# Splitting later weight chunks and the normed rows inside the first attention instead of the conditioning stage, and turning its first heads between projections

### Which function is being tuned?

```python
ada = (silu(cond_BD) @ Wada.T + bada).reshape(Bs, 1, 6, Cx)
gamma1, gamma2, scale1, scale2, shift1, shift2 = [ada[:, :, i, :] for i in range(6)]
def attn(xin):
    qkv = (xin @ Wqkv.T + qkv_bias).reshape(Bs, Lx, 3, H, D)      # H = 16, D = 32
    q, k, v = ...
    sm = exp(minimum(scale_mul_log, log(100.0)))
    qn = q / maximum(norm(q, axis=-1), 1e-12) * sm
    kn = k / maximum(norm(k, axis=-1), 1e-12)
    p = softmax(einsum('bhqd,bhkd->bhqk', qn, kn) + attn_bias, axis=-1)
    o = einsum('bhqk,bhkd->bhqd', p, v)
    return o @ Wproj.T + bproj
x = x + attn(_ln(x) * (scale1 + 1.0) + shift1) * gamma1
x = x + (gelu_tanh((_ln(x) * (scale2 + 1.0) + shift2) @ Wfc1.T + bfc1) @ Wfc2.T + bfc2) * gamma2
# then a second attention (sparse mask), a third (RoPE, one kv head) with a gated MLP, and eight small experts
```

### What does the change do?

In conditioning, only the first weight chunk is split; chunks 1 and 2 go to a buffer that outlives the stage. The rope tables and the row statistics keep their work, in another order, and TensorE gets 18 products of no use ahead of the first modulation product, and 8 in place of 11 at the end. The split of `hf` into `hTh` and `hTl`, the splits of chunks 1 and 2 and the exponential of the head scales move into the first attention: `hf` is now split by row tile, so that the projection of a tile waits for its own part only. In the attention, one scaling of all q and k heads becomes one for each head just ahead of its stacking; heads 0 and 1 of group 0 are turned before and after the last projection of group 1; the first two scores go between the turns of heads 2 and 3. For groups 1 to 3 the guess, the first and the second Newton step of the inverse root go to three steps in place of two. The later projections stand two steps later, and the modulation jobs at steps 26, 33 and 38 in place of 24, 36 and 40. `prob` and `PT` hold the same data; `prob` is allocated earlier.

```diff
@@ condition, scalar
+                norm.scalar_row(act)
                 for g in range(len(GROUPS)):
                     act.wait_ge(mod_mm, g + 1)
                     act.activation(rows[:, g, :], pm[g][:], ACT.Copy).then_inc(mod_rows, 1)
-                norm.scalar_row(act)
-                split(0)
-                split(1)
+                act.wait_ge(chunk_in, 16)
+                act.activation(wh[:, 0:GW], stage[:], ACT.Copy).then_inc(chunk_hi, 1)
                 act.wait_ge(mod_read, 2)
                 norm.scalar_values(act)
-                split(2)
-                act.wait_ge(sml_min, 1)
-                act.activation(R.smB[:], R.smB[:], ACT.Exp)
@@ condition, tensor
+                pe.wait_ge(id_done, 1)
+                pe.wait_ge(c32_done, 1)
+                for _ in range(18):
+                    pe.matmul(pm[1][:, 0:256], R.ident[:], R.c32[:].rearrange("p i k c -> p (i k c)"), start=True, stop=True)
+                product(0)
+                norm.tensor_turn(pe, 0)
+                norm.tensor_turn(pe, 1)
+                product(1)
                 pe.wait_ge(cond_in, 2 * 16)
+                sums(0)
+                sums(1)
+                norm.tensor_turn(pe, 2)
+                norm.tensor_turn(pe, 3)
                 pe.wait_ge(chunk_hi, 1)
-                for _ in range(11):
+                for _ in range(8):
                     pe.matmul(pm[0][:], R.identr[:], wh[:, 0:C], start=True, stop=True)
@@ condition, vector (gpsimd's chunk_lo(pool, 0) is gone too)
-                v.wait_ge(chunk_hi, 2)
-                chunk_lo(v, 1)
-                norm.vector_split(v)
-                v.wait_ge(small_in, 3 * 16)
-                v.tensor_scalar_min(R.smB[:], R.smB[:], float(np.log(np.float32(100.0)))).then_inc(sml_min, 1)
...
-                v.wait_ge(chunk_hi, 3)
-                chunk_lo(v, 2)
+                v.wait_ge(chunk_hi, 1)
+                v.tensor_tensor(wl[:, 0:GW], stage[:], f32(wh[:, 0:GW]), ALU.subtract)
@@ attention
-        PROJ_AT = {GS * (hg - 2) + 2 * t + 1: (hg, t) for hg in (2, 3) for t in range(NT)} if is0 else {}
+        PROJ_AT = {GS * (hg - 2) + 2 * t + 3: (hg, t) for hg in (2, 3) for t in range(NT)} if is0 else {}
...
-        MOD_AT = (24, 36, 40) if is0 else (15, 18, 31, 34) if is1 else ()
+        MOD_AT = (26, 33, 38) if is0 else (15, 18, 31, 34) if is1 else ()
...
-        for j in range(4):
+        if is0:
+            START = START[0:7] + [("q", 0, 0), ("k", 0, 0), START[7], ("q", 0, 1), ("k", 0, 1)]
+        for j in range(2 if is0 else 0, 4):
             START += [("q", 0, j), ("k", 0, j)] if is0 else [("q", 0, j)]
@@ attention, tensor
-                        if hg == 3 and t == 0:
-                            pe.wait_ge(w_lo, 2)
+                        if hg == 0:
+                            pe.wait_ge(h_done, t + 1)
+                        elif t == 0:
+                            pe.wait_ge(*((w_lo, 2) if hg == 3 else (chunk_lo, 4 * hg)))
...
                 for job, i in with_banks(START)[0]:
+                    if is0 and job in (("q", 0, 2), ("q", 0, 3)):
+                        scores(job[2] - 2)
                     run(job, i)
...
-                for n in range(AHEAD):
+                for n in range(0 if is0 else AHEAD):
                     scores(n)
@@ attention, scalar
+                def split_chunk(i):
+                    act.wait_ge(R.chunk_in[i - 1], 16)
+                    act.activation(wh[:, i * GW:(i + 1) * GW], R.chunks[:, i - 1, :], ACT.Copy).then_inc(chunk_hi, 1)
...
                 for job, i in with_banks(START)[0]:
+                    if is0 and job == START[0]:
+                        split_chunk(1)
+                    if is0 and job == START[1]:
+                        split_chunk(2)
+                    if is0 and job == START[3]:
+                        act.wait_ge(sml_min, 1)
+                        act.activation(R.smB[:], R.smB[:], ACT.Exp).then_inc(sml_exp, 1)
                     run(job, i)
@@ attention, vector
                     rsqrt_guess(v, *qk_tiles)
-                    qk_newton(0)
...
                         if s == (3 if hg == 1 else 2):
                             qk_guess()
                         if s == (4 if hg == 1 else 3):
+                            qk_newton(0)
+                        if s == (5 if hg == 1 else 4):
                             qk_factors(hg)
...
+                def low_chunk(i, first=0, last=4):
+                    v.wait_ge(chunk_hi, i)
+                    here = slice(first * GW // 4, last * GW // 4)
+                    part = slice(i * GW + here.start, i * GW + here.stop)
+                    v.tensor_tensor(wl[:, part], R.chunks[:, i - 1, here], f32(wh[:, part]),
+                                    ALU.subtract).then_inc(chunk_lo, last - first)
+
                 if is0:
+                    for t in range(NT):
+                        part = slice(t * P, (t + 1) * P)
+                        v.tensor_copy(hTh[:, :, part], R.first_hf[:, :, part])
+                        v.drain()
+                        v.tensor_tensor(hTl[:, :, part], R.first_hf[:, :, part], f32(hTh[:, :, part]),
+                                        ALU.subtract).then_inc(h_done, 1)
+                    low_chunk(1)
+                    v.wait_ge(R.small_in, 3 * 16)
+                    v.tensor_scalar_min(R.smB[:], R.smB[:], float(np.log(np.float32(100.0)))).then_inc(sml_min, 1)
                     v.wait_ge(small_in, 16)
                     for t in range(NT):
                         v.wait_ge(raw_done, t + 1)
...
                         qk_norms(t, 1)
+                        if t < NT - 1:
+                            low_chunk(2, (0, 1, 3)[t], (1, 3, 4)[t])
                     qk_guess()
+                    qk_newton(0)
+                    v.wait_ge(sml_exp, 1)
                     qk_factors(0)
                     v.drain()
-                    qk_scale(v, 0)
-                    v.drain()
-                    v.wait_ge(mask_in, 16)
...
                 if is0:
                     for j in range(4):
+                        head = of_group(0).rearrange("p t (s j d) -> p t s j d", s=2, d=HD)[:, :, :, j, :]
+                        factor = nrm[:, 1, :].rearrange("p (t s j) -> p t s j", s=2, j=4)[:, :, :, j, None]
+                        v.tensor_tensor(head, head, factor.to_broadcast([P, NT, 2, HD]), ALU.mult)
+                        v.drain()
                         stack_head(0, j)
+                    v.wait_ge(mask_in, 16)
```

More of the change, by code:

```diff
@@ L280, in condition @@
         S = Scope(nc, ctx, "cond")
-        NW = 3
         GROUPS = (L0_SCALE1, L0_SHIFT1)
         wh, wl = weights
+        S.sb("chunks", [P, 2, GW])
         w = S.sb("w", [P, len(GROUPS), NK, C])
-        stage = S.sb("stage", [P, NW, GW])
+        stage = S.sb("stage", [P, GW])
         rows = S.sb("rows", [P, 2, C])
@@ L289, in condition @@
         norm = Norm(S, R, NT, L0.eps, L0.rms, L0_SCALE1, L0_SHIFT1, [S.ps(f"pn{k}", [P, 512]) for k in range(NK)],
-                    S.sb("xn", [P, NT, C]), S.sb("hf", [P, NK, T]))
+                    S.sb("xn", [P, NT, C]), R.first_hf)
         w_in = [S.sem(f"w_in{i}") for i in range(len(GROUPS))]
-        small_in, c_in, cond_in, silu_done, c32_zero, c32_done, mod_mm, mod_read, mod_rows, mod_sum = (
-            S.sem(n) for n in ("small_in", "c_in", "cond_in", "silu_done", "c32_zero", "c32_done", "mod_mm", "mod_read",
+        c_in, cond_in, silu_done, c32_zero, c32_done, mod_mm, mod_read, mod_rows, mod_sum = (
+            S.sem(n) for n in ("c_in", "cond_in", "silu_done", "c32_zero", "c32_done", "mod_mm", "mod_read",
                                "mod_rows", "mod_sum"))
@@ L301, in condition @@
         pos_in, tab_dve, tab_act = (S.sem(n) for n in ("pos_in", "tab_dve", "tab_act"))
[L302 to L307, removed]
+        id_zero, id_done, chunk_in, chunk_hi = (S.sem(n) for n in ("id_zero", "id_done", "chunk_in", "chunk_hi"))
         with nc.Block() as block:
@@ L318, in _ @@
                 sp.dma_start(R.mb[:], D["mod_b"]).then_inc(cond_in, 16)
-                for i in range(NW):
-                    sp.dma_start(stage[:, i], D["l0a_w"][:, i * GW:(i + 1) * GW]).then_inc(chunk_in[i], 16)
+                sp.dma_start(stage[:], D["l0a_w"][:, 0:GW]).then_inc(chunk_in, 16)
+                for i in (1, 2):
+                    sp.dma_start(R.chunks[:, i - 1], D["l0a_w"][:, i * GW:(i + 1) * GW]).then_inc(R.chunk_in[i - 1], 16)
                 for dst, src in ((R.gb[:], D["l3_gb"]), (R.smB[:], bcast_rows(D["sml"])), (R.vb[:], D["v_bias"])):
-                    sp.dma_start(dst, src).then_inc(small_in, 16)
+                    sp.dma_start(dst, src).then_inc(R.small_in, 16)
             @block.gpsimd
@@ L330, in _ @@
                                    base=0, pattern=[[-1, P]], channel_multiplier=1).then_inc(id_done, 1)
-                pool.wait_ge(chunk_hi, 1)
-                chunk_lo(pool, 0)
             @block.scalar
```

(52 more changed lines are left out.)

### What did one profiled run look like?

The page is one execution under the profiler, slowest core; times in us unless marked ns, Lnnn a source line. Parts: engine busy times, 40 slices in busy tenths (PEclk is TensorE's granted clock), DMA queues, the critical chain, the costliest instruction groups (busy, mean ns, idle before and its releaser), DMA issues. The chain is left out here.

```text
span 578.9 us, 10446 instructions; the slowest of 8 cores (573.9 to 578.9 us)
## 1 busy us (share of the span) xinstructions
PE 505.8 (87%) x3685; PEld 415.9 (72%) x3685; DVE 343.5 (59%) x1033; ACT 313.4 (54%) x743; POOL 140.1 (24%) x138
## 2 busy tenths in 40 slices
PE   0969999979895999999979899999688779999886
PEld 0668978757674677778758867779556659999674
DVE  4446676687756634533366665765478265686464
ACT  1614996768861624333035788985378244464351
POOL 0200585474101113711402420000042002212050
PEclk9979799999998999999979999999779969999999
DMA  7538000212000894210050063000500066650001
GB/s 210 180 111 217 2 1 2 76 53 95 1 2 1 259 346 185 74 72 1 0 184 1 1 196 117 1 2 1 181 38 2 0 194 245 219 192 27 20 0 39
DMA packets 9893, 51.30 MB, mean 89 GB/s; under 512 B 2288, under 2 KB 3184, under 8 KB 5744
## 3 DMA queue, kind: packets, MB, share of 16 engines
q1 hardware_dynamic: 9552, 50.60, 26.4%
q10 hardware_dynamic: 288, 0.02, 0.0%
HBM read 50.09 MB, written 0.52 MB: 87 GB/s over the span
## 5 line engine op out<-in xcount | busy, mean ns | idle before, releaser
L1185 ACT ACTIVATE l0a_prob<-l0a_prob,l0a_nmin 128x512 f32<-128x512 f32 x64 | 46.1, 721 | 13.7 <-DVE l0a_nmin L1371 13.6
L1371 DVE CUSTOM_DVE_ANT_0 l0a_prob<-l0a_psS,l0a_mask 128x512 f32<-128x512 f32 x64 | 42.8, 686 | 5.5 <-issue 5.3
L1885 DVE TENSOR_TENSOR res_l0m_wl<-res_l0m_stage,res_l0m_wh 128x1024 fp32r<-128x1024 f32 x14 | 18.7, 1341 | 35.6 <-ACT res_l0m_wh L1847 35.6
L1021 PE MATMUL l0a_psT<-res_ident,l0a_prob 128*128 128x128 f32 x256 | 39.3, 275 | 0.5 <-ACT l0a_PT L1194 0.5
L1945 POOL TENSOR_TENSOR l0m_hidl<-l0m_hid,l0m_hidh 128x512 fp32r<-128x512 f32 x16 | 20.8, 1300 | 69.9 <-DVE l0m_hidh L1904 69.9
L1021 PEld LDWEIGHTS l0a_psT<-res_ident,l0a_prob 128*128 128x128 f32 x256 | 30.7, 141 | 7.8 <-issue 2.6
L1790 PE MATMUL l2m_psG<-res_hTh,res_l2m_wh 128*128 128x256 f32 x124 | 35.2, 284 | 0.0
L1790 PE MATMUL l2m_psG<-res_hTl,res_l2m_wh 128*128 128x256 f32 x124 | 35.1, 283 | 0.0
L1790 PE MATMUL l2m_psG<-res_hTh,res_l2m_wl 128*128 128x256 f32 x124 | 35.0, 282 | 0.0
L1194 ACT ACTIVATE l0a_PT<-l0a_psT 128x512 f32<-128x512 f32 x48 | 28.4, 592 | 9.4 <-PE l0a_psT L1021 9.2
L1945 POOL TENSOR_TENSOR l2m_hidl<-l2m_hid,l2m_hidh 128x256 fp32r<-128x256 f32 x16 | 11.8, 736 | 83.8 <-DVE l2m_hidh L1904 83.8
(11 more groups left out here) (465 smaller groups left out, 1584.7 us busy)
## 6 DMA issues: line engine op xcount, KB each, us to landing
res_l2m_stage<-in_l2m_w SPq DMA_DIRECT2D x8, 1536.0 KB, 6.4
res_l0m_stage<-in_l0m_w SPq DMA_DIRECT2D x8, 1024.0 KB, 6.7
l1a_wmod<-in_wmod SPq DMA_DIRECT2D x4, 1024.0 KB, 7.0
l0a_wmod<-in_wmod SPq DMA_DIRECT2D x3, 1024.0 KB, 5.7
l0m_wmod<-in_wmod SPq DMA_DIRECT2D x3, 1024.0 KB, 11.5
res_l_raw<-in_l_w SPq DMA_DIRECT2D x1, 3072.0 KB, 17.8
res_l_raw<-in_l1a_w SPq DMA_DIRECT2D x1, 2432.0 KB, 23.2
cond_stage<-in_l0a_w SPq DMA_DIRECT2D x3, 768.0 KB, 16.0
```

Of the source, the lines that this page charges most:

```text
L1021: mm = pe.transpose(psT[m % 2][:, c * P:(c + 1) * P], prob[:, m % NP, k0:k0 + P], R.ident[:])
L1185: act.activation(p, p, ACT.Exp, bias=nmin[:, n % NP:n % NP + 1], scale=-1.0, accum_out=ssum[:, n:n + 1]).then_inc(exp_done, 1)
L1371: v.tensor_tensor_reduce(prob[:, n % NP, 0:W], psS[n % NS][:, 0:W], other, -L.scale, BIG, ALU.add, ALU.min, nmin[:, n % NP:n % NP + 1]).th ...
L1885: v.tensor_tensor(wl[:, blk % 2, i, :], stage[:, blk % 2, i, :], f32(wh[:, blk % 2, i, :]), ALU.subtract).then_inc(w_lo, 1)
```

### How fast was the old version?

| what | value |
|---|---|
| time, median of 3 runs | 581.13 us (578.69 to 582.03) |
| time of the profiled execution | 580.64 us |
| span of its slowest core (core 1) | 578.9 us |
| spans of the eight cores | 573.9 to 578.9 us |
| busy in that span: PE / DVE / ACT / POOL | 505.8 / 343.5 / 313.4 / 140.1 us |
| mean granted TensorE clock of die 0 / die 1 | 0.958 / 0.959 |

### Did it help?

The kernel now needs 1.3% less time.

The kernel after takes 573.87 us (median of 4 runs, 571.16 to 574.36) against 581.14 us before (median of 4): ratio 0.9872, 95% interval 0.9829 to 0.9915, that is 7.3 us less. Its profiled execution has a slowest core (core 3) with a span of 572.1 us, before 578.9 us (core 1).

A forecast was written before the change was run, and what follows sets the result against it. Latencies bound the kernel up to the first minimum, TensorE behind it, so an earlier first minimum brings the end forward almost one for one: minus 9.5, minus 2 for clock, plus 1 returned, minus 10.5 us; 570.6 us, between 566.5 and 575.5.

The forecast's parts named there:

- the first projection 7 us earlier: Barrier after conditioning: with weight splits moved behind it or beside the projections, first projection near 27.7 instead of 34.7 us.
- 1.5 us from the turns of x: Conditioning: modulated rows ready about 1.5 us earlier because the turns go between the modulation products.
- 2 to 3 us off: First projection to first minimum, 25.3 us before: scaling by head and two heads turned within the projections save this.
- 0.5 for the splits on VectorE: Some 4 us of chunk splits added on VectorE fit mostly into its waits for projections, costing about 0.5 us.
- forecast 9.5: First minimum of the attention: comes near 50.5 us, 9.5 us earlier.
- 2 us to be won from the clock: Shorter pause ahead of projections and around first scores wins back about 2 us of reduced clock (36-45, 60-65 us).
- 1 us to be returned: Later inverse roots, later projections and VectorE's crowded start may cost 1 us of the gain.
- the case that the forecast named for no gain at all: From 65 us: postponed projections and factors delay GpSimd's group 1 stacks; each group waits 2 to 3 us; time 582 us.

### Why the forecast of about 10.5 us less came out as 7.3 us less

**The main cause of the gain is the barrier after conditioning.** Before, VectorE split weights until 34.06 us on the slowest core, while the modulated rows had been ready since 27.35 and TensorE stood still from 29.44 to 34.72. With only the splits moved behind the barrier (and no filling products at its end) the kernel took 575.16 us against 581.95, ratio 0.9892; the whole change measured 0.9872. The two intervals overlap; on the median core the splits alone brought the last minimum 5.7 us forward, the whole change 9.1. The forecast put the first projection 7 us earlier, and the median core measured 7.0 (33.7 to 26.7); the slowest core measured 5.9 (34.72 to 28.83). The barrier's part of it came as forecast: with no filling products at its end the first projection starts 1.9 us behind the rows in place of 7.3. A part of the 7.3, at most 0.7 to 1.8 us, was VectorE's split standing still beside GpSimd's (the last section shows it).

**The rows came sooner for another reason than the forecast gave.** It wanted 1.5 us from the turns of x going between the modulation products; the rows started 2.1 us sooner (23.5 to 21.5). But without the 18 filling products ahead of the first modulation product, and with the same order of turns, they started at 23.1 us: 0.4 sooner. The rest comes with the 18 products, which the forecast does not name. The two groups of sums took 1.87 and 1.71 us on every core before, and together 1.95 us on core 0 after. That the forecast's number was met is therefore luck, and the 2.1 us vary too: two other kernels with the same conditioning started their rows at 22.4 us.

**From the first projection to the first minimum** the forecast took 2 to 3 us off and added 0.5 for the splits on VectorE. On the median core it fell by 2.3 us (24.4 to 22.1), net of the splits. With the turns put back behind all projections it was 23.8 us, so turning two heads between projections and scaling by head make 1.7 us of it. With only the splits moved it was 23.6 us: the added splits fit into VectorE's waits, as forecast. The first minimum came 8.7 us earlier on the median core, 9.1 us comparing the slowest ones; forecast 9.5, for which the sum had taken the upper end of its 2 to 3 us.

**The step that failed is the loop: 2 us to be won from the clock, and 1 us to be returned by later roots, later projections and VectorE's crowded start.** Net that is 1 us off; from the first to the last minimum the median core took 108.7 us before and 108.9 us after. The clock's term had the wrong place, the returned one the wrong size.

The clock first. The half clock around the first scores did vanish (0.53 of full speed in 60 to 65 us on the slowest core before, 1.00 in 55 to 60 us after), but only three of the eight cores had it. The stretch of half clock in the first projections shrank from 6.1 us (34.7 to 40.8) to 3.4 us (30.3 to 33.7) on the slowest cores. What the median core had lost lay elsewhere: seven of eight cores were at the half clock between 118 and 138 us. No core before kept the full clock through its loop, so its length at the full clock is an estimate from two rows: 16.2 us to the twelfth minimum on the five cores with 1.00 there, and 90.7 us from there to the last on core 1, which had 1.00 all that way; together 106.9 us. After, five cores with 1.00 throughout took 108.8 to 108.9 us. So, by this estimate, the clock gave the median core 1.8 us (108.7 less 106.9) and the slowest 0.5 (1.8 lost before, 110.2 less 108.8 after), and the loop took back 1.9 in place of 1.

**Where the loop's loss comes from** is shown in part. The twelfth minimum comes 3.3 us later behind the first (16.2 to 19.5), and from there to the last the loop is 1.3 us shorter (90.7 to 89.4, both at the full clock): the delay is partly made up, and is not added again with each group, as it was in the case that the forecast named for no gain at all. Two things delay the twelfth minimum. Turning heads between projections brings the first minimum forward, but GpSimd's preparation of group 1 starts only after the fourth stacked head, which did not move forward as much: its bias begins 0.2 us behind the first minimum instead of 1.5 ahead of it. With the turns kept and all the steps of before put back, the twelfth minimum came at 17.9 us, and the loop took 110.4 us, against 108.7 with the old turns and old steps: 1.7 us, all that the turns win at the start. The postponed projections are the other: VectorE waits 4.93 us instead of 2.10 for the first turned keys of group 1 in every kernel that has them, also with the old turns, and 2.09 in the kernel with the old steps. Yet this longer wait is not lost in full: with the old turns and the new steps, and so with the wait, the loop took 107.7 us at the full clock, 0.8 more than the 106.9.

What the new steps give back goes with the clock. Between the twelfth and the last minimum, 31 of 32 cores were at the half clock for a while in the four kernels with the projections and modulation jobs at their old steps (the one before, the two with only the splits moved, the one with all steps put back), and 9 of 32 in the four with them at the new ones. Which of the two moves does it, and how, was not isolated. The third step of the roots is apart from that: with the roots alone back in two steps the loop took 110.7 us on every core, at the full clock, 1.8 us more. Why it saves that much was not isolated either.

**Why the slowest core gained less than the median.** Its span fell by 6.8 us, the median of the spans by 7.9: 9.1 at the first minimum, less 1.4 in the loop (108.7 to 110.2) and 0.9 behind it (410.1 to 411.0; why was not looked into). It is one of the three cores that fell to the half clock in the loop. The clock differs between cores in conditioning already. Stretch from 18 to 26 us of the kernel after, cores 0 and 2 (length, busy time of TensorE, its weight loads, VectorE, ScalarE and GpSimd, then the granted clock, the DMA share and GB/s):

```profile
18.00:26.00 8.00, 5.62 (x40) 4.07 (x32) 3.24 (x6) 6.02 (x7) 0.00 (x0) 1.00 0.60 203
18.00:26.00 8.00, 8.00 (x36) 6.15 (x36) 1.99 (x3) 4.34 (x6) 0.00 (x0) 0.50 0.52 174
```

Cores 0, 1, 4 and 7 had 1.00 there and spans of 564.4 to 566.4 us; cores 2, 3, 5 and 6 had 0.50 to 0.79 and spans of 569.3 to 572.1. At the half clock (the 1.2 GHz level) the sums took 3.57 us on core 2, at the full one 1.95 us on core 0, and the 8 filling products, which end last on core 2, 3.62 and 2.13 us. Core 2's first projection came 4.4 us after core 0's (30.38 and 26.02). This is also where the filling products were found to cut both ways: 11 of them held the barrier for 3.3 us on one core when only the splits had been moved, and without them that kernel's first projection came 2.3 us sooner.

The Trainium skill, "TensorE: Matmul & The Clock Gate", part 1, says that the default state is throttled and that activity releases it, and that the same kernel shows a different number of slow matmuls from run to run. The trace agrees with the first: the same modulation product took 1.93 to 1.94 us on all eight cores without TensorE work ahead of it, and 1.06 to 1.07 us behind the 18 filling products. It shows the second between cores: the eight ran the same instructions in one execution, and half of them had less than the full clock between 18 and 26 us.

### What carries over to other kernels?

Ahead of a barrier only the work belongs that the next stage's first instruction needs; everything else goes behind it, cut in the order in which it is asked for. Once such work is moved, look again at what ends last: products that only keep the clock up cost nothing while another engine is later, and hold the barrier as soon as none is. When the start of a pipelined loop is brought forward, look at what was tied to the old start (here GpSimd's preparation of the next group): if it does not come forward too, the loop can pay the gain back (here 1.7 us of 1.7 with the old steps). And before a core is taken as the one "at the full clock", read its granted clock over the whole stretch that is compared: a loop of 107.3 us before and one of 108.8 after look 1.5 us apart, and by the estimate above are 1.9, as the first had a dip to half at 120 us.

### What was not expected of the hardware?

The granted clock's rows show 1.00 for the early part of conditioning also where TensorE took almost twice as long for the same work: before, the first modulation product took 1.93 us (from 14.51 on core 1) and the sums 3.58 us in all, both beside a granted clock of 1.00; after, with 18 products ahead of it, the product took 1.07 us and the sums 1.95 (core 0). There the length of equal instructions is the better witness of the rate.

VectorE's split of one weight chunk took 2.98 us when it started while GpSimd split another (22.50 to 25.95 us, kernel before, core 1), and 1.75 us alone; both rows are of the same shape. Timeline of the kernel before:

```profile
22.50 3.45 POOL L307 TENSOR_TENSOR res_l0a_wl<-cond_stage,res_l0a_wh 128x1536 fp32r<-128x1536 f32 x1 [20.78 <-ACT res_l0a_wh L338]
24.58 2.98 DVE L307 TENSOR_TENSOR res_l0a_wl<-cond_stage,res_l0a_wh 128x1536 fp32r<-128x1536 f32 x1 [0.52 <-ACT res_l0a_wh L338]
```

On the eight cores the two overlapped for 0.8 to 1.9 us, and VectorE's split took 2.43 to 3.52 us; each time it ended 1.6 us after GpSimd's did. So it did next to nothing of its 1.75 us of work while GpSimd's ran. The kernel after splits its one chunk on VectorE alone in 1.76 us, and has no such overlap in conditioning. The Trainium skill, "Trainium Architecture — The Big Picture", "What this means for kernel authors", says that VectorE and GpSimd contend for a shared pair of ports with an exclusive lock. The trace agrees, for these two operations: 1.2 us more for the same work on core 1, and an end that follows GpSimd's by 1.6 us whatever the overlap, where an even sharing would have let VectorE advance meanwhile.
